# A linear attention block of a four-part kernel, recast from four sequences of eight tiles into eight software-pipelined units of four tiles

**Profiler page.** The page is one execution under the profiler, slowest core; times in us unless marked ns, Lnnn a source line. Parts: engine busy times, 40 slices in busy tenths (PEclk is TensorE's granted clock), DMA queues, the critical chain, the costliest instruction groups (busy, mean ns, idle before and its releaser), DMA issues.

```text
span 5500.0 us, 167167 instructions
## 1 busy us (share of the span) xinstructions
PE 5017.4 (91%) x53828; PEld 3567.6 (65%) x53828; DVE 4044.2 (74%) x14381; ACT 3709.9 (67%) x8147; POOL 3503.0 (64%) x2645
## 2 busy tenths in 40 slices
PE   8999987775899999999999999999999999999997
PEld 5667765554666666666666666666666666666665
DVE  6722223333888888888888888888888888888886
ACT  2234431111788888888888888888888888888886
POOL 5500001112777787878887778778787778788875
PEclk9999996665999999999999999999999999999998
DMA  1010000001111121111111112111121111211111
GB/s 39 1 31 0 0 9 0 0 0 38 34 39 37 35 52 43 39 37 39 48 47 37 39 37 50 45 39 37 36 52 42 41 35 41 50 45 37 39 35 47
DMA packets 165565, 186.03 MB, mean 34 GB/s; under 512 B 82450, under 2 KB 97820, under 8 KB 164348
## 3 DMA queue, kind: packets, MB, share of 16 engines
q1 hardware_dynamic: 165500, 185.20, 13.8%
HBM read 129.69 MB, written 3.67 MB: 24 GB/s over the span
## 4 chain that ended last, share of the span: by engine, by line
PE 39%; DVE 22%; issue 8%; POOL 4%; DVEq 1%; POOLq 0%; ACT 0%; DMA 0%; SPq 0%; ACTq 0%
DVE logits L1734 6%; DVE logits L1717 6%; PE bank L1826 5%; PE bank L1944 5%; PE bank L1843 5%; PE bank L1906 4%; PE bank L1862 3%; PE bank L1917 3%; PE bank L1891 3%; PE bank L1875 3%; PE bank L1832 3%; POOL ln_var_eps L1513 2%; DVE qk_roped L1685 2%; DVE rope_sin_part L1686 2%; DVE rope_sin_part L1687 2%
## 5 line engine op out<-in xcount | busy, mean ns | idle before, releaser
L1480 POOL TENSOR_TENSOR inv_norm<-sumsq_clamped,neg_half 128x32 f32<-128x32 f32 x192 | 1050.1, 5470 | 23.4 <-POOL sumsq_clamped L1477 15.2
L1471 POOL TENSOR_TENSOR qk_roped<-qk_roped,rope_sin_part 128x1024 f32<-128x1024 f32 x384 | 907.0, 2362 | 7.6 <-DVE rope_sin_part L1687 7.6
L1826 PE MATMUL bank<-wqk,x_shift_T 128*128 128x512 f32 x1536 | 793.9, 619 | 16.0 <-ACT x_shift_T L1544 1.1
L1604 ACT ACTIVATE logits<-logits,neg_max,q_logit_scale 128x128 f32<-128x128 f32 x1536 | 631.4, 485 | 215.7 <-DVE neg_max L1726 215.7
L1734 DVE TENSOR_SCALAR logits<-logits,row_max,q_logit_scale 128x128 f32<-128x128 f32 x1536 | 757.2, 553 | 0.0
L1499 POOL TENSOR_TENSOR attn_out_T<-attn_out_T,inv_denoms 128x512 f32<-128x512 f32 x384 | 483.6, 1280 | 202.4 <-DMA inv_denoms<-row_scratch 200.5
L1875 PEld LDWEIGHTS bank<-identity,logits 128*128 128x128 f32 x3072 | 353.9, 142 | 377.8 <-issue 357.7
L1875 PE MATMUL bank<-identity,logits 128*128 128x128 f32 x3072 | 481.4, 280 | 127.6 <-DVE logits L1734 125.9
L1612 ACT ACTIVATE weights_T<-bank 128x512 f32<-128x512 f32 x768 | 442.0, 595 | 175.1 <-PE bank L1875 172.8
L1685 DVE TENSOR_TENSOR qk_roped<-bank,rope_tab 128x512 f32<-128x512 f32 x768 | 509.2, 663 | 8.6 <-ACT squares L1561 8.6
L1513 POOL TENSOR_SCALAR ln_var_eps<-ln_mean_var 128x1 f32<-128x1 f32 x192 | 145.7, 759 | 569.0 <-DVE ln_mean_var L1758 568.3
(11 more groups left out here) (248 smaller groups left out, 12387.4 us busy)
## 6 DMA issues: line engine op xcount, KB each, us to landing
inv_denoms<-row_scratch SPq DMA_DIRECT2D x384, 256.0 KB, 4.0
v_first_window<-v SPq DMA_DIRECT2D x383, 128.0 KB, 2.4
wqk<-in_L_ffn_Wqkv SPq DMA_DIRECT2D x6, 1024.0 KB
wv<-in_L_ffn_Wqkv SPq DMA_DIRECT2D x6, 512.0 KB
wo<-in_L_ffn_Wo SPq DMA_DIRECT2D x6, 512.0 KB, 4.0
denoms_packed<-denoms_rows SPq DMA_DIRECT2D x192, 8.0 KB
row_scratch<-inv_denoms_packed SPq DMA_DIRECT2D x192, 8.0 KB, 1.4
out<-layer_x SPq DMA_DIRECT2D x4, 512.0 KB, 4.4
```

Of the source, the lines that this page charges most:

```text
L1471: pool.tensor_tensor(t1[:, par, part], t1[:, par, part], t2[:, part], ALU.add).then_inc(u_made, 1)
L1480: pool.tensor_tensor(rn[:, par, :], ssc[:, par, :], neg_half[:, :], ALU.pow).then_inc(rn_made, 1)
L1604: e = act.activation(Sm[:, par, h, :], Sm[:, par, h, :], ACT.Identity, bias=nb[:, par, h:h + 1], scale=rq8[:, par, h:h + 1])
L1826: pe.matmul(BANK[f"qk{j}"][:, :], xsT[:, par, :], wqk[:, j * 512:(j + 1) * 512], start=True, stop=True).then_inc(qk_done, 1)
```

**Starting point.**

- median of 3: 5518.66 us (5517.65 to 5520.72)
- profiled execution: time, span: 5501.78 us, 5500.0 us
- PE / DVE / ACT / POOL busy, whole span: 91% / 74% / 67% / 64%
- granted TensorE clock, whole span: 0.956

**Task.**

```python
q_f = jax.nn.elu(jnp.einsum('bhnd,hdf->bhnf', q, proj)) + 1.0
k_f = jax.nn.elu(jnp.einsum('bhnd,hdf->bhnf', k, proj)) + 1.0
kv = jnp.einsum('bhnf,bhnd->bhfd', k_f, v)
attn = jnp.einsum('bhnf,bhfd->bhnd', q_f, kv)
k_sum = jnp.sum(k_f, axis=2)
z = 1.0 / (jnp.einsum('bhnf,bhf->bhn', q_f, k_sum) + EPS_ATTN)
attn = attn * z[..., None]
attn = attn.transpose(0, 2, 1, 3).reshape(b, n, d)
x = residual + attn @ w_out.T + b_out
x = _layernorm(x, gamma, beta)
h = jax.nn.gelu(x @ w1.T + b1, approximate=False)
x = x + h @ w2.T + b2
x = _layernorm(x, gamma, beta)
```

**Patch.** The block is cut into eight units of four tiles. All engines go through 15 unrolled steps; in step n each engine takes, in a fixed order, stages of up to five different units (`on(stage, n, lag)` is stage of unit n - lag). Intermediate tiles are double-buffered or held in rings of four. Six PSUM banks are handed round by a fixed list of uses, and each use waits for the use of the same bank before it (`free_bank`); two banks hold the key-value sums. The key sums are 16 further columns beside the key-value sums, so one matmul of 144 columns yields attention and denominators. The lower part of a feature is now `Relu` with scale -1 and `Exp` with scale -1, both on ACT, and `min` on DVE is gone. The bias matmuls are gone: GpSimd adds `b_out` to the normed input and `b2` to the normed x1. DVE and ACT stages not shown do the work that they did before.

```diff
-def linear_block(nc, sb, sem, bank, ident, ones_row, x, c):
+def linear_block(nc, sb, sem, bank, ident, x, c):
...
+    USES = [
+        ("turn_x1", 4, 4),
+        ("up0", 4, 4),
+        ("up1", 3, 4),
+        ("up2", 2, 4),
+        ("up3", 5, 4),
+        ("attend0", 0, 3),
+        ("attend1", 1, 3),
+        ("queries1", 0, 2),
+        ("turn_at", 2, 3),
+        ("turn_z", 4, 1),
+        ("queries2", 3, 2),
+        ("project", 2, 3),
+        ("keys0", 1, 1),
+        ("keys1", 4, 1),
+        ("keys2", 5, 1),
+        ("down", 2, 4),
+        ("values", 0, 1),
+        ("queries3", 1, 2),
+        ("keys3", 4, 1),
+        ("queries0", 0, 1)]
+    BANK = {use: bank[b] for use, b, _ in USES}
+    ps_kv = bank[6:8]
+    LAST = 7
+
+    def free_bank(pe, use, n):
+
+        i = [name for name, _, _ in USES].index(use)
+        for j in range(i - 1, i - 1 - 12 * len(USES), -1):
+            before, _, lag = USES[j % len(USES)]
+            u = n - lag + j // len(USES)
+            if BANK[before] is BANK[use] and 0 <= u < UNITS:
+                signal, per_unit, k = EMPTIED[before]
+                pe.wait_ge(signal, per_unit * u + k)
+                return
+
+    def in_steps(step):
+
+        for n in range(UNITS + LAST):
+            step(n)
+
+    def on(stage, n, lag, *more):
+        if 0 <= n - lag < UNITS:
+            stage(n - lag, *more)
...
+            def add_b_out(u):
+                if u == 0:
+                    pool.wait_ge(loaded, 16 * N_LOADS)
+                pool.wait_ge(z_made, u + 1)
+                need(pool, x1_made, u - RING + 1)
                 apart(pool)
+                pool.tensor_tensor(zb[:, u % RING, :, :], z[:, u % 2, :, :], rows(b_out), ALU.add).then_inc(zb_made, 1)
+
+            def gain1(u):
+                pool.wait_ge(z1_made, u + 1)
+                apart(pool)
+                pool.tensor_tensor(gm1[:, :, :], z1[:, u % 2, :, :], rows(gamma), ALU.mult).then_inc(gained1, 1)
+                pool.wait_ge(gained1, u + 1)
+                need(pool, x1n_turned, u - 1)
+                apart(pool)
+                pool.tensor_tensor(x1n[:, u % 2, :, :], gm1[:, :, :], rows(beta), ALU.add).then_inc(x1n_made, 1)
+                pool.wait_ge(x1n_made, u + 1)
+                need(pool, x2_made, u - 1)
+                apart(pool)
+                pool.tensor_tensor(x1nb[:, u % 2, :, :], x1n[:, u % 2, :, :], rows(b2), ALU.add).then_inc(x1nb_made, 1)
...
+                on(ln_rstd0, n, 0)
+                on(ln_rstd2, n, 6)
+                on(gain2, n, 6)
+                on(ln_rstd1, n, 3)
+                on(gain1, n, 3)
+                on(add_b_out, n, 1)
+            in_steps(step)
...
+            def exp_k(u, t):
+
+                act.wait_ge(k_done, 4 * u + t + 1)
+                need(act, kf_made, 4 * (u - 1) + t + 1)
+                apart(act)
+                act.activation(low[:, 0, t, :], BANK[f"keys{t}"][:, :], ACT.Relu, scale=-1.0).then_inc(k_low, 1)
+                act.wait_ge(k_low, 4 * u + t + 1)
+                act.activation(low[:, 0, t, :], low[:, 0, t, :], ACT.Exp, scale=-1.0).then_inc(k_exp, 1)
...
+                on(exp_q, n, 2, 0)
+                on(evac_x1, n, 4)
+                on(gelu, n, 4)
+                on(evac_at, n, 3)
+                on(evac_z, n, 1)
+                on(exp_q, n, 2, 1)
+                on(exp_k, n, 1, 0)
+                on(exp_k, n, 1, 1)
+                on(exp_q, n, 2, 2)
+                on(exp_k, n, 1, 2)
+                on(evac_v, n, 1)
+                on(exp_q, n, 2, 3)
+                on(exp_k, n, 1, 3)
+            in_steps(step)
...
+            def divide(u, j):
+                i, r = u % 2, 2 * u + j + 1
+                ps = BANK[f"attend{j}"][:, 0:2 * KS].rearrange("p (t k) -> p t k", k=KS)
+                dve.wait_ge(attn_done, r)
+                dve.tensor_scalar(den[:, i, j, :, :], ps[:, :, DIM:KS], 1e-8, None, ALU.add).then_inc(den_made, 1)
+                dve.wait_ge(den_made, r)
+                dve.reciprocal(rden[:, i, j, :, :], den[:, i, j, :, :]).then_inc(rden_made, 1)
+                dve.wait_ge(rden_made, r)
+                need(dve, at_turned, u - 1)
+                for t in range(2):
+                    e = dve.tensor_tensor(at[:, i, 2 * j + t, :].rearrange("p (h d) -> p h d", d=HD), ps[:, t, 0:DIM].rearrange("p (h d) -> p h d", d=HD),
+                                          rden[:, i, j, t, :].unsqueeze(2).to_broadcast([P, H, HD]), ALU.mult)
+                e.then_inc(at_made, 1)
...
+            def add_x1(u):
+                dve.wait_ge(o_done, u + 1)
+                dve.wait_ge(zb_made, u + 1)
+                need(dve, z1_made, u - 1)
                 apart(dve)
+                dve.tensor_tensor(flat(x1[:, u % 2, :, :]), BANK["project"][:, :], flat(zb[:, u % RING, :, :]), ALU.add).then_inc(x1_made, 1)
...
+                on(ln_stats0, n, 0)
+                on(query_feature, n, 3, 3)
+                on(mask_kv, n, 2)
+                on(query_feature, n, 2, 0)
+                on(ln_stats2, n, 6)
+                on(divide, n, 3, 0)
+                on(divide, n, 3, 1)
+                on(ln_apply2, n, 6)
+                on(ln_apply0, n, 0)
+                on(add_x1, n, 3)
+                on(ln_stats1, n, 3)
+                on(key_feature, n, 1, 0)
+                on(query_feature, n, 2, 1)
+                on(key_feature, n, 1, 1)
+                on(ln_apply1, n, 3)
+                on(add_y, n, 7)
+                on(query_feature, n, 2, 2)
+                on(key_feature, n, 1, 2)
+                on(add_x2, n, 4)
+                on(key_feature, n, 1, 3)
+            in_steps(step)
...
+            def attend(u, n, j):
+                pe.wait_ge(qf_made, 4 * (u + 1))
+                pe.wait_ge(kv_made, u // 2 + 1)
+                apart(pe)
+                free_bank(pe, f"attend{j}", n)
+                for t in range(2):
+                    tok = slice((2 * j + t) * P, (2 * j + t + 1) * P)
                     for ch in range(KC):
-                        lhs = qf[:, ch, (4 * g + t) * P:(4 * g + t + 1) * P]
-                        pe.matmul(ps_m[g][:, t * DIM:(t + 1) * DIM], lhs, kv[:, ch, :], start=(ch == 0), stop=(ch == KC - 1))
-                    for ch in range(KC):
-                        lhs = qf[:, ch, (4 * g + t) * P:(4 * g + t + 1) * P]
-                        m = pe.matmul(ps_den[g][:, t * H:(t + 1) * H], lhs, ks[:, ch, :], start=(ch == 0), stop=(ch == KC - 1))
-                m.then_inc(s_["attn_done"], 1)
...
+                        e = pe.matmul(BANK[f"attend{j}"][:, t * KS:(t + 1) * KS], qf[:, u % 2, ch, tok], kvs[:, u // 2 % 2, ch, :],
+                                      start=(ch == 0), stop=(ch == KC - 1))
+                e.then_inc(attn_done, 1)
...
+            def project(u, n):
+                pe.wait_ge(atT_made, u + 1)
+                apart(pe)
+                free_bank(pe, "project", n)
+                for s in range(S):
+                    e = pe.matmul(BANK["project"][:, s * DIM:(s + 1) * DIM], atT[:, u % 2, s * P:(s + 1) * P], w_outT[:, :], start=True, stop=True)
+                e.then_inc(o_done, 1)
...
+                on(turn_x1, n, 4, n)
+                on(add_kv, n, 2, n, 3)
+                on(up, n, 4, n, 0)
+                on(up, n, 4, n, 1)
+                on(up, n, 4, n, 2)
+                on(up, n, 4, n, 3)
+                on(attend, n, 3, n, 0)
+                on(attend, n, 3, n, 1)
+                on(queries, n, 2, n, 1)
+                on(turn_at, n, 3, n)
+                on(turn_z, n, 1, n)
+                on(queries, n, 2, n, 2)
+                on(project, n, 3, n)
+                on(keys, n, 1, n, 0)
+                on(keys, n, 1, n, 1)
+                on(keys, n, 1, n, 2)
+                on(down, n, 4, n)
+                on(values, n, 1, n)
+                on(queries, n, 2, n, 3)
+                on(keys, n, 1, n, 3)
+                on(add_kv, n, 1, n, 0)
+                on(add_kv, n, 1, n, 1)
+                on(queries, n, 1, n, 0)
+                on(add_kv, n, 1, n, 2)
+            in_steps(step)
```

More of the change, by code:

```diff
@@ L777, in linear_block @@
     KC = H * NF // P
-    SEQS = TILES // SEQ_TILES
     S = 4
     W = S * P
+    UNITS = TILES // S
+    KS = DIM + H
+    RING = 4
     wqk = sb("lin_wqk", [P, 2, DIM])
@@ L794, in linear_block @@
     ks_mask = sb("lin_ks_mask", [P, KC, H])
[L795 to L803, removed]
+    neg_half = sb("lin_neg_half", [P, S])
+    st = sb("lin_ln_stats", [P, 3, 2, S, 6])
+    mv = sb("lin_ln_mean_var", [P, 3, RING, S, 2])
+    ve = sb("lin_ln_var_eps", [P, 3, 2, S])
+    rstd = sb("lin_ln_rstd", [P, 3, 2, S])
+    z = sb("lin_z", [P, 2, S, DIM])
+    zb = sb("lin_z_and_b_out", [P, RING, S, DIM])
+    zT = sb("lin_z_T", [P, RING, W])
+    v1 = sb("lin_v_and_one", [P, 2, S, DIM + 1])
+    low = sb("lin_low", [P, 2, S, W])
+    kf = sb("lin_kf", [P, S, H * NF])
+    qf = sb("lin_qf_T", [P, 2, KC, W])
+    kvs = sb("lin_kv_and_ksum", [P, 2, KC, KS])
```

(279 more changed lines are left out.)

189 lines of the change are left out of this document (33 added, 156 removed).

**Outcome.** The kernel now needs 5.0% less time.

The changed kernel takes 5240.84 us (median of 4, 5227.16 to 5248.59); the kernel before, run beside it, takes 5518.15 us. The ratio is 0.9497 with a 95% interval of 0.9474 to 0.952: about 277 us less. The profiled execution took 5248.59 us, its span 5246.7 us, with a granted clock of 0.985 over the whole span.

What follows compares the result with a forecast made beforehand. With units overlapped, PE's work was taken to bound the linear block: 200 + 20 + 10 + 60 = 290 us, 260 us less than before, giving 5260 us for the kernel, between 5215 and 5315.

Steps and rivals of the forecast that it cites:

- the overlap of units from different sequences: Linear block: chains of four or five units overlap, so a unit should cost what its fullest engine needs.
- the PE work that went away: Linear block: 16-column denominators and bias matmuls listed as gone from a unit's PE work, with no size given.
- 25 us of PE work: One unit of the linear block: 10.8 + 12.8 + 1.4 us of PE instructions, all other engines lying under PE.
- PE's waits at the handovers: Old linear block: one sequence's chain is the limit, PE waits at every handover, and its clock is low, at 0.66.
- 200 us of PE work: Linear block: PE work of eight units at 25 us each.
- 20 of loads: Linear block: some 20 us of loads and feature weights ahead of the first unit.
- 10 for the last norm: End of the linear block: about 10 us for the last norm.
- 60 for filling and draining: Linear block: some 60 us, as steps of filling and draining hold little PE work but a full chain.
- The way to end slower: Linear block: fixed order makes engines wait within every step; some 575 us, 5545 us in all; chance of slower 0.03.

**Why the prediction was right.**

**The outcome.** The time before was 5518 us, the time after 5241 us; 5260 with a range of 5215 to 5315 was forecast. The change is in the linear attention block alone, which went from 549.5 to 260.0 us.

**The main cause is the overlap of units from different sequences.** With the changed kernel's PE instructions and stages, but each sequence drained before the next began, the block took 415.7 us instead of 260.0, so the overlap across sequences is worth 156 us by itself. The whole new schedule is worth 188 us with the new PE work, that is with the denominators inside the attention matmuls and the biases on GpSimd (448.2 us in the old order, 260.0 in the new), and 209 us with separate denominator and bias matmuls (549.5 and 340.5). These two figures also take in the feature's lower part, which moved from DVE to ACT, the overlap inside a sequence and the unrolling of the loop; these were not tried apart.

**The second cause is the PE work that went away.** Denominators inside the attention matmuls and biases on GpSimd are worth 101 us in the old order and 80 us in the new. That is a third of the gain, and the prediction had only listed it as gone from PE's work, without a term of its own. In the old order 96 us of PE's busy time were these instructions, and 40 us more came off instructions that stayed.

**What bounds a unit.** The prediction priced a unit at 25 us of PE work from 0.45 us for 512 columns and 0.114 us for 128, and said that every other engine lies below. In the middle of the pipeline a unit came every 25.29 us, with PE busy 172.0 of 180 us and ACT, the next fullest, 114.0. With the separate denominator and bias matmuls put back, a unit took 33.28 us and PE was busy 178.3 of 180: PE sets the time there, not the handovers.

**The clock.** The prediction put the kernel before's low clock down to PE's waits at the handovers, and expected the overlap to raise it. It rose: in the block before, PE was busy 396 of 549.5 us at a mean granted clock of 0.67; with each sequence drained the mean was 0.81; in the middle of the pipeline it was 1.00, the 2.4 GHz level. The same 1188 instructions took 260.1 us of busy time in the old order, 246.8 us drained and 210.3 us overlapped. So of the 188 us that the order is worth with the new PE work, 138 are idle time that went, and 50 are PE instructions that got shorter as the clock rose. But waits are not all that went with the low clock, as these windows of the kernel before show, the block and one stretch of a sequence:

```profile
787.00:1336.50 549.50, 396.31 (x1572) 282.31 (x1572) 170.94 (x496) 92.61 (x138) 70.34 (x79) 0.67 0.01 3
...
1121.00:1161.00 40.00, 39.30 (x164) 35.54 (x164) 7.36 (x22) 1.83 (x3) 1.31 (x3) 0.50 0.00 0
```

From 1121 to 1161 us PE went through attention with its separate denominators and projection with its biases, almost without idle time, at 0.50, the 1.2 GHz level. The clock had fallen near 1104 us, among waits of 1.4 to 1.7 us for query features, and rose again only near 1176 us, in the up projection. The Trainium skill, "TensorE: Matmul & The Clock Gate", Part 1 ("The HAM clock gate"), says that the throttled state is the default and that activity releases it; these traces agree in part, with 1.00 where PE was busy 172.0 of 180 us, but 0.50 where it was busy 39.3 of 40. PE's busy time in a profile thus didn't by itself tell the clock. Why the clock stayed low there was not tried.

**The term that was mis-sized.** The sum was 200 us of PE work, 20 of loads, 10 for the last norm and 60 for filling and draining, 290 us in all. Measured: 8 x 25.29 = 202, 18.0 ahead of the first unit, 14.5 behind the last feed-forward matmul, and 227.5 - 202 = 25 us for filling and draining. That term was more than twice too large: already in its second step the pipeline holds two units, PE was busy 16.9 us of the first 20 after 820 us, at full clock, and in the whole 227.5 us it sat idle for only 21.

**What the kernel's time does not show of it.** The block gave 289.5 us, the kernel by its medians 277 us, and by the two profiled executions 253 us. The rest of the profiled difference lies outside the block: from the block's last add to the end, which is the unchanged local transformer, the trace before has 4163.6 us and the one after 4193.6 us, and what comes ahead of the block took 6 us more. The other three traces, two of them with the changed kernel's stages in the block, have 4157.8, 4167.9 and 4152.0 us for the same code. So it is likely, but with one trace of the changed kernel not shown, that this differs between executions and isn't an effect of the change. The forecast's closeness to 5241 thus owes something to luck: the block came out 30 us shorter than forecast, and 12 us of that don't appear in the kernel's median.

**The way to end slower** that was named, a unit again costing its whole chain of 67 us and the block 575, did not come about; even with each sequence drained the block took only 415.7 us.

**What to carry to other kernels.**

This loop, whose passes don't depend on each other and whose fullest engine ran at 0.67 of the clock and was idle a quarter of the time, was rightly priced, once its passes overlap, by the fullest engine's work at full clock; the rates stood in a neighbouring stage of the same trace where that engine is hardly ever idle. Price the instructions that vanish as their own term, from the spacing with and without them rather than from the nearest shape, and look at the granted clock where they run. Read the saving in the stage itself too: one unchanged stage took up to 42 us more in one trace than in another here, more than many changes are worth.

**What the runs showed of the hardware that was not expected.**

A bias as a matmul with one row costs far more than its columns: in the pipelined block with the biases put back as matmuls, at a clock of 1.00, it added 0.61 us to a projection tile of 0.22 us and 0.61 us to a tile of 0.89 us in the feed-forward's second matmul, where an instruction of 128 columns takes 0.11 us. Only a part is the bias's own: in the projection the two bias instructions took 0.41 us, and the two of the tile beside them 0.42 us instead of 0.22. Why wasn't tried. A denominator matmul of 16 columns costs nearly what one of 128 costs: eight instructions took 0.82 us beside 0.97 us.

The same kind of stage ran at either clock level with PE busy throughout: attention with separate denominators took place at 0.50 in the kernel before (PE busy 39.3 of 40 us) and at 0.99 in the middle of the pipeline with these matmuls put back (178.3 of 180 us).

The local transformer, with the same instructions in all five kernels, took 4152.0 to 4193.6 us. In the longest of them its scaling of the logits on DVE took 572 ns a time on average, in the other four 547 to 553, with a median near 340 and single ones of up to 1454 ns; what lengthens them wasn't tried.
